# Weight loads on ScalarE's queue behind the first packed operands, modulation with features on partitions, three more q/k buffers, and a new hand-written order

### Which function is being tuned?

```
# block 0
ada = silu(c @ ada1_w + ada1_b) @ ada2_w + ada2_b            # (2, 6*256): shift, scale, gate, twice
q, k, v = x @ qkv_w                                         # 16 heads of 16
a = softmax(mask(q k^T / 4)) v ; a = a @ proj_w + proj_b
x = x + gate_msa * (layernorm(a) * (1 + scale_msa) + shift_msa)
m = gelu(x @ fc1_w + fc1_b) @ fc2_w + fc2_b                 # hidden 1024
x = x + gate_mlp * (layernorm(m) * (1 + scale_mlp) + shift_mlp)
# block 1
emb = silu(c) @ ada_w + ada_b                               # (2, 6*256)
x = x + gate * (gelu(modulate(ln(x)) @ ssm_w1 + b1) @ ssm_w2 + b2)   # hidden 256
x = x + gate * (gelu_tanh(modulate(ln(x)) @ ff_w1 + b1) @ ff_w2 + b2) # hidden 512
```

### What was edited?

The order is new from end to end. The steps `ld/name` issue each weight load from ScalarE's queue; the first, `ld/proj`, waits until the last packed queries of chunk 0 (`qa/0/3`) and the last packed keys (`ka/0/1`) have landed. Only `ada1` and `ada2` are loaded at the start. Three q/k buffers (`EARLY`) lie in the memory of `hid`, where the raw `adb` weights come later. `ada/n` has features on partitions: 24 matmuls, each of a 128 x 128 weight block by two columns, in one bank; `adaE` (DVE) adds the bias and makes all products in that form; `rT` (one PE transpose) and `rE` (ACT) make rows of them for `mod`. `rowsA`, `rowsP`, `colT`, `cols` are gone. `fc2` is loaded over the place of the second batch's x, so `ldx/2`, `ldx/3` wait for its split. PE makes six transposes of the identity before the branch and eight after it, ACT one small activation before the branch. The statistics get a place of their own for each layer norm.

```diff
+EARLY = {("qhi", 0, 0): 0, ("qhi", 0, 1): 1, ("khi", 0, 0): 2}
...
 ORDER = ...
-    xhi/0/0 xhi/0/1 xlo/0/0 whi/q xlo/0/1 wlo/q xhi/1/0 q/0/1 xhi/1/1 masks whi/k whi/v q/0/0 qhi/0/1 xlo/1/1 maskd qlo/0/1 ada1 qhi/0/0
-    wlo/k qst/0/1 qlo/0/0 k/0/0 xlo/1/0 qst/0/0 k/0/1 biashl silu q/1/1 ldfc1 split/proj wlo/v qa/0/2 ada/0 khi/0/1 klo/0/1 qa/0/3
...
+    xhi/0/1 xhi/0/0 xlo/0/1 whi/q xlo/0/0 wlo/q q/0/0 xhi/1/1 xhi/1/0 xlo/1/1 ada1 whi/k xlo/1/0 in/ada2 qhi/0/0 wlo/k q/0/1 qlo/0/0 masks
+    qst/0/0 k/0/0 silu q/1/0 qhi/0/1 khi/0/0 qlo/0/1 maskd whi/v klo/0/0 k/0/1 qhi/1/0 biashl kst/0/0 q/1/1 khi/0/1 qa/0/0 qlo/1/0 qst/0/1
+    ada/0 klo/0/1 wlo/v qst/1/0 ka/0/0 qa/0/1 kst/0/1 v/0/0 adaE/0 qhi/1/1 qlo/1/1 s1/0/0/0 s1/0/0/1 max/0/0/0/0 qst/1/1 s1/0/0/2
+    max/0/0/0/1 s1/0/0/3 qa/0/2 max/0/0/1/0 rT/0 rE/0 ldxT/3 max/0/0/1/1 s1/0/1/0 mod/0 max/0/0/2/0 v/0/1 ka/0/1 max/0/0/2/1 ldxT/2
+    max/0/0/3/0 s1/0/1/1 qa/0/3 max/0/0/3/1 max/0/1/0/0 vec/0 mT/0/0 mhi/0/0 max/0/1/0/1 s1/0/1/2 mlo/0/0 vev/0/1 md/0/0 s1/0/1/3
+    max/0/1/1/0 xhi/2/1 max/0/1/1/1 s1/0/2/0 xhi/2/0 xlo/2/1 vev/0/0 ld/proj max/0/1/2/0 s1/0/2/1 ld/fc1 in/proj max/0/1/2/1 xlo/2/0
+    ld/ssm1 in/fc1 max/0/1/3/0 s2/0/0/0/0 ld/adb max/0/1/3/1 q/2/0 max/0/2/0/0 max/0/2/0/1 exp/0/0/0/0/0 split/proj s2/0/0/0/1 qhi/2/0
...
+    max/0/3/0/0 oT/0/0 qst/2/1 ld/fc2 s1/0/3/2 ld/xt0 in/fc2 on/0/0 ada/1 xhi/3/0 mlo/0/2 xhi/3/1 max/0/3/0/1 md/0/2 max/0/3/1/0
+    max/0/3/1/1 split/ssm1 ld/ssm2 in/xt0 max/0/3/2/0 ld/ff2 max/0/3/2/1 ld/xt1 in/xt1 s2/0/1/0/0 split/ff1 adaE/1 s1/0/3/3 s2/0/1/0/1
...
     def gpsimd(pool):
-        load_weights(pool, ada1_raw, ada1_w, s_ada1_raw)
-        load_weights(pool, ada2_raw, ada2_w, s_ada_raw[0])
-        load_weights(pool, proj_raw[:, :, :], proj_w, s_raw["proj"])
-        load_weights(pool, ssm1_raw[:, :, :], ssm_w1, s_raw["ssm1"])
-        load_weights(pool, ff1_raw[:, :, :], ff_w1, s_raw["ff1"])
-        load_weights(pool, adb_raw[:, :, :], adb_w, s_ada_raw[1])
...
     def scalar(act):
+        load_weights(act, ada1_raw, ada1_w, s_ada1_raw)
+        load_weights(act, ada2_raw, ada2_w, s_ada_raw[0])
...
+            elif kind == "ld":
+                name = step[1]
+                if name == "proj":
+
+                    act.wait_ge(s_qa[NG - 1], 32)
+                    act.wait_ge(s_ka0[1], 32)
+                if name == "adb":
+                    for was in (("qst", 0, 0), ("qst", 0, 1), ("kst", 0, 0)):
+                        act.wait_ge(*stored(was))
+                    load_weights(act, adb_raw[:, :, :], adb_w, s_ada_raw[1])
+                elif name in ("xt0", "xt1"):
...
+                else:
+                    if name == "fc1":
+                        act.wait_ge(s_x_lo, max(upto("xlo", c, h) for c in range(NCH) for h in range(2)))
+                    elif name == "fc2":
+                        act.wait_ge(s_qkv_lo, 3)
+                    elif name in ("ssm2", "ff2"):
+                        act.wait_ge(*split_done("fc1"))
...
+            elif kind == "adaE":
...
+                dve.tensor_tensor(modulation[:, :, :, :].rearrange("p r k b -> p (r k) b"),
+                                  ps[:, TOOK["ada", n][0], 0:6 * KC * B].rearrange("p (r b) -> p r b", b=B), bias, ALU.add).then_inc(s_ada_sum, 1)
...
+                    for i in range(2):
+                        dve.tensor_tensor(dst[:, 0, i], shift[:, i], gate[:, i], ALU.mult)
+                        last = dve.scalar_tensor_tensor(out=dst[:, 1, i], in0=scale[:, i], scalar=1.0, in1=gate[:, i], op0=ALU.add, op1=ALU.mult)
...
             elif kind == "ada":
...
-                for i, dst in enumerate(take(step)):
+                dst, = take(step)
+                for f in range(6 * KC):
                     for k in range(KC):
...
+                        last = pe.matmul(dst[:, f * B:(f + 1) * B], (ada2_raw, adb_raw)[n][:, k, f * P:(f + 1) * P], (silu0, silu1)[n][:, k, :],
+                                         start=k == 0, stop=k == KC - 1)
...
+        for _ in range(8):
+            pe.transpose(ps[:, BANKS - 1, 0:P], ident[:, :], ident[:, :])
```

More of the change, by code:

```diff
@@ L190, in given_back @@
         return last_of(("xlo", step[1], 0), ("xlo", step[1], 1))
-    return {"ada1": ("silu",), "ada": ("rowsA",) + step[1:], "colT": ("cols",), "upb": ("upbs",)}[kind]
+    return {"ada1": ("silu",), "ada": ("adaE",) + step[1:], "rT": ("rE",) + step[1:], "upb": ("upbs",)}[kind]
 PLACE = {step: n for n, step in enumerate(ORDER)}
@@ L214, in numbered @@
             free[what].append((thing, step))
-        if kind in TAKES and not (kind in ("pv", "dn") and step[-1] > 0):
+        if kind in TAKES and step not in EARLY and not (kind in ("pv", "dn") and step[-1] > 0):
             what, number = TAKES[kind]
@@ L342, in pipelined, with qk_slot @@
     s_out = sem("out_stored")
-    RAW = {"proj": (proj_raw[:, :, :], "proj", 16), "fc1": (fc_raw, "fc1", 16), "ssm1": (ssm1_raw[:, :, :], "ssm1", 16),
-           "ff1": (ff1_raw[:, :, :], "ff1", 16), "fc2": (fc2_raw, "fc2", 16), "ssm2": (ssm2_raw, "down", 32), "ff2": (ff2_raw, "down", 32)}
+    RAW = {"proj": proj_raw[:, :, :], "fc1": fc_raw, "ssm1": ssm1_raw[:, :, :], "ff1": ff1_raw[:, :, :], "fc2": fc2_raw, "ssm2": ssm2_raw, "ff2": ff2_raw}
+    def qk_slot(step):
+        return hid[:, EARLY[step], :, :] if step in EARLY else qk_buf[:, TOOK[step][0], :, :]
     def split_done(name):
@@ L381, in taken_away @@
         table = {"Olo": s_t_lo, "T1lo": s_t_lo, "T2lo": s_t_lo, "T3lo": s_t_lo, "qlo": s_qk_lo, "klo": s_qk_lo, "vev": s_v, "max": s_max,
[L382 to L384 removed]
+                 "mlo": s_m_lo, "exp": s_exp, "oT": s_oT, "o": s_o_sb, "on": s_o, "gelu": s_gelu, "y": s_y, "upbs": s_upb, "adaE": s_ada, "rE": s_rows_out}
+        if kind in ("silu", "cen"):
+            return {"silu": s_silu, "cen": s_cen}[kind], {"silu": 3, "cen": 2}[kind] * upto(*step)
         return table[kind], upto(*step)
@@ L504, in sync @@
+                for part in ((0,), (1,), (0, 1))[n]:
+                    sp.wait_ge(s_mod_out[part], 16)
+                    if n == 2:
+                        sp.wait_ge(s_mod_out[1 - part], 16)
+                    b = n // 2
+                    sp.dma_start(vec[:, b, 4 * part:4 * part + 4, :], mod_dram[part, b:b + 1, :, :].broadcast_to([P, 4, C])).then_inc(s_vec[n], 16)
             elif kind == "ldx":
                 a = step[1]
-                sp.wait_ge(s_qkv_lo, 3)
+                sp.wait_ge(*split_done("fc2"))
@@ L630, in scalar @@
                     if m == 0:
[L631 removed]
+                        act.wait_ge(s_ada, upto("adaE", 1))
                     act.activation(parts[0][:, 0, at], src[:, 0, :], ACT.Identity, scale=cols[:, 0, col, b:b + 1])
@@ L639, in scalar @@
                 act.wait_ge(s_qk_mm, upto(*of))
-                for was in BEFORE[step]:
+                for was in () if step in EARLY else BEFORE[step]:
                     if was[0] == "xlo":
@@ L695, in scalar @@
                     act.wait_ge(*split_done("ff2"))
+                if m == 0 and what != "fc":
                     act.wait_ge(s_upb, 1)
@@ L2321, in _ @@
         def _(pe):
+            pe.wait_ge(s_ident, 2)
+            for _ in range(6):
+                pe.transpose(ps[:, BANKS - 1, 0:P], ident[:, :], ident[:, :])
             choose(pe, "tensor")
```

385 lines of the change are left out of this document (176 added, 209 removed).

### What does the profiler show before the change?

One profiled execution on the slowest core, in us unless ns is written; L12 is line 12 of the kernel. 1 busy time (PEld: TensorE's weight loads), 2 busy tenths in 40 slices (PEclk: granted clock), 3 DMA queues, 4 the chain that ended last, 5 costly groups with the idle time before them and its releaser, 6 DMA issues. The chain is left out here.

```text
span 435.1 us, 7407 instructions
## 1 busy us (share of the span) xinstructions
PE 366.5 (84%) x2492; PEld 275.7 (63%) x2492; DVE 246.8 (57%) x536; ACT 239.8 (55%) x443; POOL 184.1 (42%) x195
## 2 busy tenths in 40 slices
PE   2986668989999999979989899998896898986662
PEld 1510434636698866867858566797773887975662
DVE  3510677366947866672576998474637465055621
ACT  4320144366576378966666878857656745322450
POOL 5329089242244542343236224344534355354350
PEclk9988657589999999998999999999988999896897
DMA  7999926233252014010020110000000000000001
GB/s 227 382 360 247 315 88 202 88 134 119 86 166 73 3 55 131 2 60 2 4 62 1 38 41 2 9 19 28 2 0 2 0 26 26 1 0 2 0 3 55
DMA packets 20673, 33.28 MB, mean 76 GB/s; under 512 B 2051, under 2 KB 12457, under 8 KB 20500
## 3 DMA queue, kind: packets, MB, share of 16 engines
q1 hardware_dynamic: 19700, 28.27, 20.8%
q0 software_dynamic: 928, 4.46, 2.7%
HBM read 22.38 MB, written 9.98 MB: 74 GB/s over the span
## 5 line engine op out<-in xcount | busy, mean ns | idle before, releaser
L569 POOL TENSOR_TENSOR p_hid<-p_gelu,p_hid 128x512 fp32r<-128x512 f32 x56 | 72.8, 1304 | 91.6 <-ACT p_hid L710 91.1
L790 DVE TENSOR_REDUCE p_nmax<-ps 128x2 f32<-128x512 f32 x128 | 81.6, 681 | 48.7 <-PE ps L986 46.7
L680 ACT ACTIVATE p_probs<-ps 128x512 f32<-128x512 f32 x128 | 68.8, 600 | 31.2 <-PE ps L998 27.0
L587 POOL TENSOR_TENSOR x_all<-x_all,p_vec 128x512 f32<-128x512 f32 x32 | 40.7, 1278 | 38.9 <-PE ps L913 17.0
L888 PE MATMUL ps<-p_fc_hi,p_hid 128*128 128x256 f32 x256 | 54.8, 301 | 1.8 <-POOL p_hid L569 1.8
L888 PEld LDWEIGHTS ps<-p_fc_hi,p_hid 128*128 128x128 f32 x256 | 44.0, 202 | 4.2 <-POOL p_hid L569 2.6
L710 ACT ACTIVATE p_hid<-p_gelu 128x512 fp32r<-128x512 f32 x56 | 35.2, 631 | 13.6 <-PE ps L888 12.4
L986 PE MATMUL ps<-p_ka,p_qa 49*128 49x256 f32 x256 | 31.5, 347 | 12.1 <-issue 3.9
L986 PEld LDWEIGHTS ps<-p_ka,p_qa 49*128 49x128 f32 x256 | 22.4, 217 | 29.7 <-issue 23.2
L888 PE MATMUL ps<-p_m_hi,p_fc_hi 128*128 128x256 f32 x128 | 37.8, 295 | 2.9 <-DVE p_m_lo L769 2.9
L888 PE MATMUL ps<-p_fc_lo,p_hid 128*128 128x256 f32 x128 | 37.6, 293 | 0.0
(11 more groups left out here) (164 smaller groups left out, 846.3 us busy)
## 6 DMA issues: line engine op xcount, KB each, us to landing
p_qa<-pq_dram SPq DMA_DIRECT2D x32, 192.0 KB, 3.6
pq_dram<-p_qk_buf SPq DMA_DIRECT2D x8, 512.0 KB, 4.0
pq_dram<-p_qk_buf SPq DMA_DIRECT2D x8, 256.0 KB, 4.7
p_big_raw<-in_L_cond_fc_w SPq DMA_DIRECT2D x2, 1024.0 KB, 12.5
x_all<-in_x SPq DMA_DIRECT2D x4, 512.0 KB, 11.9
out<-x_all SPq DMA_DIRECT2D x8, 256.0 KB, 2.2
p_probs<-in_L_cond_ada_w POOLq DMA_DIRECT2D x1, 1536.0 KB, 10.7
p_adb_raw<-in_L_cond_ada_w POOLq DMA_DIRECT2D x1, 1536.0 KB, 16.8
```

Source lines behind the costliest of these rows:

```text
L569: pool.tensor_tensor(hid[:, TOOK[of][0], 1, :], gelu_out[:, TOOK[("gelu",) + step[1:]][0], :], hid[:, TOOK[of][0], 0, :].bitcast(F32), ALU ...
L587: pool.tensor_tensor(tiles(m, h), tiles(m, h), vec[:, m // NCH, SHIFT[L], :].rearrange("p (o c) -> p o c", o=1).broadcast_to([P, 2, C]), A ...
L680: act.activation(probs[:, kt, 2 * p + e, :], ps[:, TOOK["s2", a, g, kt, p][e], :], ACT.Exp, scale=SCALE).then_inc(s_exp, 1)
L790: dve.tensor_reduce(nmax[:, u % 2, e, 0, at:at + 2], ps[:, TOOK["s1", a, g, j][e], :].rearrange("p (t n) -> p t n", t=2), axis=AX.X, op=AL ...
```

### How long did it take before?

| | us |
|---|---|
| median of 3 runs (lowest, highest) | 438.95 (438.17, 440.12) |
| the profiled execution: its own time | 436.83 |
| its span, first to last instruction | 435.1 |
| PE busy in the span (share) | 366.5 (84%) |
| DVE, ACT, POOL busy | 246.8, 239.8, 184.1 |
| mean granted TensorE clock | 0.914 of full |

### Faster or slower?

New time over old: 0.948, so faster.

The changed kernel takes 416.12 us, median of 4 runs (414.57 to 416.91); the kernel before took 438.56 beside it (437.91 to 440.12). The ratio is 0.948, with a 95% interval of 0.944 to 0.952. The profiled execution took 414.57, its span is 412.8 us, against 436.83 and 435.1 before. Some runs of a kernel are over 1.5% longer than its fastest; ratios and intervals leave those out, medians do not. The forecast was 421, likeliest 414 to 428.

The account below looks back on a forecast made before the run. TensorE was taken to bound the middle (100 to 310 us), with the start loose and the end a chain. 436.83 - 15.0 - 2 = 419.8, plus 2.1 gives 421.9, rounded down to 421; likeliest 414 to 428, range 407 to 434.

Parts of the forecast that it names:

- First term: Start, round trip of queries and keys through memory: packed keys there at 27 us, bounds 24 and 38.7.
- the other 6.5 MB: Start: the part of the 13.69 MB of early transfers that the wait in `ld/proj` holds back, keeping keys near 27.
- The rival built on the rule: Start: queues share the DMA engines, early transfers still crowd; keys at 38.7, second pass at 50.5, 434 to 437 us; chance 0.05.
- Second term: Attention's start, from scores to second pass: 11.8 us instead of 18.1, second pass at 38.8, gain there 23.0 us.
- Third term: Attention: `ada/1`, formerly filling the early wait, now costs 5.4 to 10.8 us there, taken as 8.
- net gain 15.0: Start: gain of 23.0 us at the second pass less 8 for `ada/1`.
- The middle is the same work: Middle, 100 to 310 us, taken as bound by TensorE: change 0, with 6 us either way for the new order.
- Fourth term: End: two `up` steps more behind the first half's last `dn`, worth 0 to 3 us, taken as 2.
- At nothing: Parts costed at zero: `adaE`, ten loads on ScalarE's queue, modulation-row products, warm-up transposes, batch 1's x waiting for `fc2`'s split.
- rival (d): ScalarE stopped by its own loads waiting for GpSimd's split of `fc1`, later exponentials behind them: slower, 443 us; chance 0.06.
- Rival (b): Start: held weights cross q stores and the first units' maxima; some 10 us given back, 431 us; chance 0.16.
- Rival (a): Start: operands at the byte floor, `ada/1` at full clock, less half-clock time; 406 to 414 us; chance 0.18.

Follow-up runs that it names:

- number 4: Changed kernel with the loads of proj, ssm1 and ff1 issued early, without the wait for packed operands, and fc1's load moved: 412.49 us, ratio 0.944.
- number 12: Changed kernel with only the two query and key buffers of the kernel before, first packed loads ahead of the second stores: 416.75 us, ratio 0.956.
- number 9: Changed kernel's code and order up to 98 us, then the order of the kernel before, four additions moved to remove a seam: 433.89 us, ratio 0.991.
- numbers 5 and 9: Number 5: kernel before with its own first 266 steps, then the changed order, with old loads, modulation and buffers: 428.57 us, ratio 0.980.
- numbers 4 and 8: Number 8: changed kernel without the 6 and 8 transposes of the identity ahead of TensorE's first product: 415.41 us, ratio 0.951.

### Why was the prediction right, and by which steps not?

**First term, keys at 26 to 27, scores at 27: 29.61.** Right within 3 us, and the order of SP's steps came as it was summed: keys asked for at 22.45, where the sum had 21.3 to 22.1. From there to the scores it took 7.2 us, where the sum had 5. Before, SP asked at 39.45, behind six query loads and two loads of x, and after it had waited 7.0 us for a key store to land. The key store is issued at 16.20 where it was at 28.66, which is 12.5 of the 17.0 us; the other 4.5 are the shorter way from there to the key loads, its two parts landing in 2.4 and 2.7 us where the medians before were 8.5 and 10.1. What "the other 6.5 MB" that are "held back" have to do with that is in part open: the 2 MB that number 4 let go left the packed loads' landing as it was, and no run let go the 2 MB of x or the 1.5 MB of `adb` ahead of the packed keys. The buffers are not needed for it (number 12). No run took the order of SP's steps alone.

As for the page DMA: Bandwidth & Descriptors of the Trainium skill, section Issuing engines are not separate DMA queues: number 4 agrees that transfers of different queues interleave, since there the loads of `proj` and `ssm1`, issued on ScalarE's queue near 6 us, landed in 11.1 and 11.2 us beside SP's traffic, 2.7 and 5.5 in the changed kernel. The rival built on the rule, keys at 38.7, fell all the same.

**Second term, 11.8 us to the second pass: 14.7.** The maxima's transfer took 5.9 us from its issue (38.43) to the scores (44.30), where I had put 3.7; in that row VectorE ended TensorE's wait, at a DMA share of 0.03 where it is 0.86 here. The gain there was 17.5 us and not 23.0.

**Third term, `ada/1` for 8 us: 10.33.** It lay in the range, 5.4 to 10.8, at its upper end; the rows at a clock of 0.51 were the near ones. 17.5 - 10.3 = 7.2, near the 7.5 of number 9, though number 4 shows that a delay at the second pass need not last. So the step "net gain 15.0" is off by half: 2.6 at the first scores, 2.9 on the way to the second pass (2.2 of it one transfer's landing) and 2.3 in `ada/1`.

**"The middle is the same work; I take 0, with 6 either way."** This is the step that failed. 197.38 of 210 us busy looked like a bound, and 310 to 391 us stood in no row of mine. But half of the 21.3 idle us between 120 and 369 were waits behind layer norms, and the new order covers 9 us of those. That the order does it is shown by numbers 5 and 9; that it does it there, by the waits of TensorE by releaser. Over the whole span of the kernel before, such a wait is the largest of that view, and the prediction read past it:

```profile
PE ps L913 <- DVE p_tz L866: 11.0, 6, 3.9
```

Between the marks the gain is 15.5 us, of which the idle time explains 10.9. The clock from 288 to 369 us, 0.96 before and 1.00 after, would be some 3 (81 x 0.04) of the 4.6 us by which the busy time is shorter; the rest I can't place.

So the total is near the forecast in part by luck: start and end gave 6.8 us where 17 were summed, and the middle, at 0 with 6 either way, gave 15.5.

**Fourth term, the end, -2:** it was +1.4 by the mark, so the two `up` steps gave nothing that shows there: from that mark to the end of the span numbers 4 and 8, with the new order, take 44.5 and 45.3 us, the kernel before and number 9, with the old one, 44.5 and 45.6.

**At nothing:** ScalarE was not stopped by its loads, and rival (d) fell. Rival (b) fell too: the first maxima came 2.2 us later than summed, and the time is far from 431. GpSimd's split of `fc1` ends at 55.72 and `ld/ssm2` is issued at 58.79; the long idle time of ScalarE behind these loads is for TensorE, behind `ada/1`:

```profile
70.63 1.57 ACT L664 ACTIVATE p_probs<-ps 128x512 f32<-128x512 f32 x3 [10.82 <-PE ps L1008]
```

The transposes at 0 stand; the early buffers under the first term have no price of their own. Rival (a) asked for `ada/1` at full clock and did not come; the time came near its range for another reason.

### What carries over to other kernels?

A stretch in which one engine is busy 94% still hides what an order can win: ask for that engine's waits by releaser before calling it bound, and price the edit that changes the order as a term with its own rows. A gain read at one early mark (17.5 us at the second pass) is worth only what is left at the next point that something else sets (7.5 us at the first projection); number 4 gave up 4.4 us there and its time is no worse. To split a change of order, run each head with the other's rest, and look for the seam before believing the sum.

### What did the runs show of the hardware?

TensorE's granted clock can fall while TensorE is never idle. The changed kernel in short stretches (columns as above), around `ada/0`, which runs from 18.23 to 24.94, and `ada/1`, which begins at 59.54:

```profile
16.90:20.00 3.10, 3.10 (x24) 2.82 (x22) 2.36 (x5) 0.39 (x2) 0.00 (x0) 1.00 0.52 180
...
23.00:26.00 3.00, 3.00 (x15) 3.00 (x15) 0.57 (x5) 0.00 (x0) 0.00 (x0) 0.50 1.07 371
...
56.00:59.00 3.00, 1.00 (x9) 0.72 (x8) 0.99 (x2) 1.56 (x4) 1.53 (x2) 1.00 0.98 242
59.00:62.00 3.00, 3.00 (x18) 2.76 (x17) 2.97 (x8) 0.81 (x2) 2.04 (x2) 0.61 0.91 290
62.00:65.00 3.00, 3.00 (x15) 3.00 (x16) 1.17 (x2) 0.00 (x0) 1.35 (x1) 0.50 1.01 332
...
83.00:86.00 3.00, 3.00 (x16) 1.24 (x18) 0.83 (x2) 1.69 (x4) 2.92 (x4) 0.50 0.39 130
86.00:89.00 3.00, 3.00 (x25) 1.71 (x24) 2.86 (x6) 1.23 (x3) 2.55 (x2) 0.84 0.00 0
```

From full (2.4 GHz) it went to half (1.2 GHz) inside both stretches of small products, in which weight loads fill all the time (3.00 of 3.00 us in the second pair of busy figures at 0.50), and after `ada/1` it stayed there until 86 us, through `upb` and attention. Only `ada/0` had no idle time before it; ahead of `ada/1` TensorE was busy 1.00 of 3.00 us. In number 4, where TensorE was busy 5.66 of the 6.30 us before it, `ada/1` ran at 1.00 for its first 3 us and fell then:

```profile
62.30:63.30 1.00, 1.00 (x11) 1.00 (x10) 1.00 (x3) 0.05 (x1) 0.00 (x0) 1.00 0.95 325
...
65.30:66.30 1.00, 1.00 (x7) 1.00 (x6) 0.00 (x0) 0.00 (x0) 0.00 (x0) 0.50 1.02 374
```

The old kernel's first modulation, 512 columns to a weight load, kept TensorE as busy at 1.00, with weight loads for 0.42 of 3.00 us. Its second, as wide, lost the clock, after a stretch in which TensorE was busy 0.92 of 3.00 us:

```profile
20.00:23.00 3.00, 3.00 (x8) 0.42 (x7) 0.00 (x0) 0.00 (x0) 1.56 (x2) 1.00 1.02 414
...
26.00:29.00 3.00, 0.92 (x4) 0.20 (x3) 1.24 (x3) 1.83 (x5) 0.00 (x0) 1.00 1.04 388
29.00:32.00 3.00, 3.00 (x5) 0.16 (x3) 0.00 (x0) 0.04 (x1) 1.89 (x1) 0.56 1.09 295
```

So small products are not the only thing ahead of a fall, and for `ada/1` of the changed kernel the idle time before it is a rival that number 4 weakens and no run here rules out. What made the clock fall in `ada/0` and not in the old kernel's first modulation is not settled: 32 columns instead of 2 left `ada/1` at the low clock, 10.45 us against 10.33.
